# Cosine product of the rotation: one DVE instruction of 1024 columns in place of four POOL instructions of 256

**Profiler page.** How to read it: one execution, slowest core, us unless ns; L and a number is a source line. 1 busy time by engine, 2 the same in 40 slices (tenths; PEclk the granted TensorE clock), 3 DMA queues, 4 the chain that set the end, 5 groups by cost and what they waited for, 6 DMA issues and landing times.

```text
span 916.1 us, 22380 instructions
## 1 busy us (share of the span) xinstructions
PE 794.8 (87%) x8130; PEld 498.4 (54%) x8130; DVE 743.8 (81%) x2009; ACT 433.7 (47%) x929; POOL 522.4 (57%) x698
## 2 busy tenths in 40 slices
PE   3777888785989898989989998989898989989895
PEld 2656656573555465545555555555555645555553
DVE  1488888886698888888888898888888888888775
ACT  3388888833344343434443434444443434343441
POOL 4146676656366564657574655556565557574642
PEclk9799999995899997999999999999997999999998
DMA  9111122102000000000101000000000000000000
GB/s 271 37 32 52 48 58 56 51 24 58 1 13 25 13 25 13 25 12 25 32 6 36 12 25 13 25 12 25 13 25 12 25 13 25 20 17 25 2 13 12
DMA packets 31580, 28.10 MB, mean 31 GB/s; under 512 B 1360, under 2 KB 25968, under 8 KB 31472
## 3 DMA queue, kind: packets, MB, share of 16 engines
q1 hardware_dynamic: 29696, 20.98, 8.5%
q10 hardware_dynamic: 1776, 5.70, 2.0%
HBM read 18.29 MB, written 8.39 MB: 29 GB/s over the span
## 4 chain that ended last, share of the span: by engine, by line
PE 57%; POOL 13%; DVE 11%; issue 10%; ACT 8%; DMA 0%; POOLq 0%; DVEq 0%; ACTq 0%
PE bank L1211 11%; PE bank L1114 10%; POOL t L1450 6%; PE bank L1088 5%; PE bank L1159 5%; PE bank L1139 4%; PE bank L1153 4%; POOL pat L1419 3%; DVE acc L1664 3%; PE bank L1126 2%; DVE ms L1548 2%; PE bank L1169 2%; PE bank L1219 2%; ACT kTm L694 2%; DVE pT L853 2%
## 5 line engine op out<-in xcount | busy, mean ns | idle before, releaser
L1419 POOL TENSOR_SCALAR_AFFINE_SELECT pat<-pat 128x512 f32<-128x512 f32 x256 | 207.1, 834 | 206.1 <-ACT pat L1333 206.0
L1333 ACT ACTIVATE pat<-bank 128x512 f32<-128x512 f32 x256 | 138.8, 593 | 176.1 <-PE bank L1114 173.6
L1664 DVE SCALAR_TENSOR_TENSOR acc<-bank,w,acc 128x128 f32<-128x128 f32 x448 | 156.8, 350 | 24.6 <-PE bank L1211 10.9
L1211 PE MATMUL bank<-mexp,y1T 128*128 128x512 f32 x256 | 158.5, 704 | 8.3 <-DVE acc L1664 8.3
L1114 PE MATMUL bank<-qm,b_kT 32*32 32x512 f32 (+3 forms) x2048 | 145.5, 447 | 13.7 <-ACT pat L1333 12.0
L1211 PEld LDWEIGHTS bank<-mexp,y1T 128*128 128x128 f32 x256 | 43.3, 206 | 73.8 <-issue 32.9
L1351 ACT ACTIVATE zT<-bank 128x128 f32<-128x128 f32 x64 | 17.7, 277 | 131.3 <-PE bank L1159 131.3
L1153 PEld LDWEIGHTS bank<-fqT,state 128*128 128x128 f32 x480 | 64.2, 199 | 28.0 <-issue 27.9
L1159 PE MATMUL bank<-pat,vm 128*32 128x128 f32 x2048 | 70.0, 278 | 0.0
L1139 PEld LDWEIGHTS bank<-qkv,fk 128*128 128x128 f32 x480 | 61.5, 200 | 7.7 <-issue 7.7
L1139 PE MATMUL bank<-qkv,fk 128*128 128x128 f32 x480 | 64.2, 283 | 0.0
(11 more groups left out here) (152 smaller groups left out, 1594.5 us busy)
## 6 DMA issues: line engine op xcount, KB each, us to landing
xs<-x_dram SPq DMA_DIRECT2D x16, 256.0 KB
y_scratch<-y SPq DMA_DIRECT2D x16, 256.0 KB
b_xs<-x_dram SPq DMA_DIRECT2D x16, 256.0 KB, 3.2
b_y<-y_scratch SPq DMA_DIRECT2D x16, 256.0 KB, 2.8
out_dram<-outs SPq DMA_DIRECT2D x16, 256.0 KB, 2.4
w1T<-w1T_dram ACTq DMA_DIRECT2D x4, 512.0 KB, 11.7
w<-w_dram ACTq DMA_DIRECT2D x4, 512.0 KB, 13.2
pack_weights<-pack_weights_dram ACTq DMA_DIRECT2D x1, 634.0 KB, 7.8
```

The source lines that it names most:

```text
L1211: nc.tensor.matmul(to[:], y1T[b.parity][:, c * P:(c + 1) * P], mexp[:, half * 512:(half + 1) * 512], start=True, stop=True)\
L1333: nc.scalar.activation(pat[c % 2][:, g * GA:(g + 1) * GA, :].rearrange("p j q -> p (j q)"), S_BANKS[k][:], ACT.Square, scale=1.0 / DA).the ...
L1419: nc.gpsimd.affine_select(out=heads, in_=heads, compare_op=ALU.is_ge, fill=zero, base=0, pattern=[[0, GA], [1, P]], channel_multiplier=-1) ...
L1664: nc.vector.scalar_tensor_tensor(out=acc[e % 2][:, c, :], in0=src[:, k * D:(k + 1) * D], scalar=w[b.parity][:, c, e:e + 1], in1=prior, op0 ...
```

**Starting point.**

| | us |
|---|---|
| median of three runs | 919.17 (918.85 to 920.47) |
| the profiled execution | 917.81, span 916.1 |
| PE busy | 794.8 (87%) |
| DVE busy | 743.8 (81%) |
| POOL busy | 522.4 (57%) |
| ACT busy | 433.7 (47%) |

**Task.**

```
def _apply_rope(x, cos, sin):
    x_even = x[..., 0::2]
    x_odd = x[..., 1::2]
    x_rot = jnp.stack([-x_odd, x_even], axis=-1).reshape(x.shape)
    return x * cos + x_rot * sin
q = _apply_rope(_rmsnorm(q, norm_w), cos, sin)
k = _apply_rope(_rmsnorm(k, norm_w), cos, sin)
scores = jnp.einsum('bqhd,bkhd->bhqk', q, k)
pattern = jnp.square(scores / D_HEAD) * causal
z = jnp.einsum('bhqk,bkhd->bqhd', pattern, v).reshape(B, S, D_MODEL)
return x + z @ Wo.T * SCALE
```

**Change tried.**

`pool_cos` is gone from POOL's list and `dve_cos` stands in DVE's, straight behind the sine product. It writes the same `t1` by one instruction. The masks `pool_mask(b, 3, ...)` now follow `pool_mask(b, 2, 1)` directly on POOL.

```
@@ gpsimd, before the loop
         prep.tables_in(pool)
-        squared.pool_cos(b0)
         squared.pool_xxn(b0)
@@ vector, before the loop
         soft.shift(s15, dve)
+        squared.dve_cos(b0)
         squared.dve_rope(b0)
@@ signals
-        va=1, ra=1, rb=1, rc=1, rr=1, qn=1, t1=TT, t2=2, qr=1, qd=2, qT=1, qm=GA, kT=1,
+        va=1, ra=1, rb=1, rc=1, rr=1, qn=1, t1=1, t2=2, qr=1, qd=2, qT=1, qm=GA, kT=1,
@@
-    def pool_cos(b):
-        pool.wait_ge(s["qn"].sem, s["qn"].by(b))
-        pool.wait_ge(s["qr"].sem, s["qr"].by(b.prev()))
-        for c in range(TT):
-            nc.gpsimd.tensor_tensor(t1[:, c], qn[:, c], rope[:, 0, c, :].unsqueeze(1).broadcast_to([P, H2, DA]), ALU.mult).then_inc(s["t1"].sem, 1)
@@ pool_body
         pool_mask(b, 2, 1, zero)
-        if more:
-            pool_cos(n)
         pool_mask(b, 3, 0, zero)
@@
+    def dve_cos(b):
+        dve.wait_ge(s["qn"].sem, s["qn"].by(b))
+        dve.wait_ge(s["qr"].sem, s["qr"].by(b.prev()))
+        nc.vector.tensor_tensor(t1[:], qn[:], rope[:, 0].unsqueeze(2).broadcast_to([P, TT, H2, DA]), ALU.mult).then_inc(s["t1"].sem, 1)
@@ dve_body
             dve_qn(n)
             dve_swap(n)
+            dve_cos(n)
         dve_expert(b, 2, 0, T("y2a"))
         if more:
             dve_gate_sum(n)
             dve_rope(n)
         dve_expert(b, 2, 1, T("y2b"))
```

More of the change, by code:

```diff
@@ L1444, in pool_newton @@
         nc.gpsimd.tensor_tensor(rr[:], rc[:], r0[:], ALU.mult).then_inc(s["rr"].sem, 1)
[L1446 to L1450, removed]
     def pool_xxn(b):
@@ L1786, in squared_attention_and_experts @@
     phase.pool_newton = pool_newton
-    phase.pool_cos = pool_cos
+    phase.dve_cos = dve_cos
     phase.pool_rstd2 = pool_rstd2
```

**After the run.** The kernel now needs 2.3% more time.

The changed kernel took 939.40 us (median of four runs, 938.46 to 939.74), the kernel before 919.01 us beside it (median of four, 913.22 to 920.47). The ratio is 1.0232, with a 95% interval of 1.0188 to 1.0277: the change costs about 20 us. The profiled span grew from 916.1 to 937.4 us.

A forecast was written before the change was run, and what follows sets the result against it. PE was taken to wait for DVE's qr and the emptying of y2b. Per batch 1.6 - 0.32 - 0.4, about 0.85 us, over 15 or 16 batches gave 13 us: 919 + 13 = 932 us, range 924 to 940.

The forecast's parts named there:

- What bounds the kernel there: Second stage, each batch: PE waits for POOL's four products, then DVE's qr and the four accumulations emptying y2b.
- The price of the instruction: On DVE ahead of qr: one added instruction of 1024 columns, taken as 1.6 us from qr (1.57) and qn (1.63).
- The relief of the sine products: DVE's two sine products, 2.15 us together, could fall 0.8 us; with masks moving up beside them, about half, 0.4 us.
- The sum a batch: On the path to qr: 1.6 less 0.32 us is 1.28, less 0.4 us relief, about 0.85 us added a batch.
- At most 0.32 us a batch from taking the products off POOL: At qr: removing 3.68 us of POOL products returns at most DVE's 0.32 us idle time; the rest nobody waits for.
- PE's part of a batch as of fixed length: PE runs almost without a gap to the same point of the next batch, so hardly any added time is absorbed.
- The time: Whole kernel: 932 us, about 13 us over 919, range 924 to 940 us.
- no relief at all: Case where DVE's sine products get no faster: 1.28 us a batch, about 939 us.
- The direction: Whole kernel: slower, chance 0.88; faster 0.06; within 0.2% 0.06.

**Why the loss was larger than predicted.**

The main cause of the 20.4 us (919.0 to 939.4) is that the one DVE instruction stands on the path to `qr` (the rotated q and k, the sum of the cosine and the sine product, for which PE waits), and that it costs its full length and the wait for a POOL instruction besides: 1.65 us, of which 1.21 is its own. The stretch from `ms` (DVE's sum of squares, with which the normalizing of a batch's q and k begins) to the end of the four accumulations that empty `y2b` (one use of a PSUM bank, for which PE waits too) grew from 13.01 to 14.14 us in each batch, 1.13 x 15 = 17 us. With two of POOL's causal masks held back until the product was done, and nothing else changed, the kernel took 916.1 us; with the product left out altogether, 891.1 us.

- **What bounds the kernel there: right.** The prediction had PE waiting for `qr` and for the emptying of `y2b`. PE's waits for `qr` rose from 37.9 to 55.1 us.
- **The price of the instruction: right in size.** The prediction took 1.6 us from two neighbours of the same width on DVE, `qr` and `qn` (the normalized q and k); the instruction took 1.65. What it did not see is that the neighbours' 1.57 and 1.63 us held a wait for a POOL instruction already: with no mask ahead of them `qn` takes 1.22 us and `qr` 1.23.
- **The relief of the sine products: wrong in size, and the step that failed.** The prediction expected the two sine products on DVE to get half of the 0.8 us back that POOL's products had cost them, 0.4 us. They got 0.11 us (2.15 to 2.04). The masks that moved up on POOL were counted as a half burden; they were nearly a whole one, since in these traces a product of DVE waits for the POOL instruction that has begun, and that was a mask of 0.63 us in place of a POOL product of 0.71 us at its shortest. With the two masks held, the second sine product went from 1.11 to 0.68 us.
- **The sum a batch.** Predicted was the product, 1.6, less the 0.32 us that DVE had waited for POOL's last product, less the relief, 0.4: about 0.85 us. Measured: 1.56 from the start of the product to the next instruction, less the wait of 0.32, less 0.10 that the product began sooner after the sine products' start, 1.14 us. The 0.3 us between, which is the missing relief, is 4 us of the 7 that were missing. The rest of a batch, from the emptied `y2b` to the next `ms`, which is PE's part, added about 0.13 us (mean 30.09 to 30.22), another 2 us. About 1 us lies ahead of the first place that the change touches: the first `qn` began at 207.47 us in place of 206.24, and at 206.5 to 206.9 in the four variants of the changed kernel, so most of this part is spread and not the change.
- **At most 0.32 us a batch from taking the products off POOL: wrong.** With the product on neither engine the kernel took 891.1 us, 27 us less than before, 1.9 us a batch. `ms` to `y2b` took 12.25 us in place of 13.01, because `qr` began 0.40 us earlier and had itself been waiting for a mask (1.57 to 1.23), and PE kept its full clock behind the shorter wait in all but one of fourteen batches. The prediction treated PE's part of a batch as of fixed length.
- **The time.** 939.4 us lies at the upper edge of the range of 924 to 940 (the measured ratio of 1.0232, applied to the 919.17 us that the prediction started from, gives 940.5), where the prediction had put no relief at all. That the two agree so closely is luck in part: there was 0.10 us of relief a batch, and PE's part added about as much. The direction, the path and the order of size held.

How the turns look: in the changed kernel DVE's `qn` and POOL's mask began within 0.1 us of each other, the mask took 0.63 us and `qn` 1.63; the next mask took 1.61 us, and so on in strict alternation through all four DVE instructions. The Trainium skill, page "SBUF — State Buffer", section "Who interferes with whom", has a rule for this: a DVE instruction with two SBUF inputs contends with a GpSimd instruction that reads SBUF, and the shared port pair, the only thing they contend for, is an exclusive lock. This case agrees: the accumulations, which read one operand from PSUM, took about 0.35 us each with and without a POOL product beside them, while `qn`, with both operands in SBUF, took 1.63 us beside masks and 1.22 without.

What stays open: two of the fourteen batches of before took 45.6 us where the others took 41.7 to 43.1, with the same DVE stretch of 13.01 us and a lower granted clock for longer. Which batches get such a clock was not tried. The thirteen later runs of the kernel before spread from 915.3 to 922.8 us, with a mean granted clock of 0.935 in the shortest and 0.926 in the longest, so a few us of any one time here go with the clock. Open too is why the changed kernel and the one with the product moved behind the next four accumulations both settle at batches of 44.37 us, though their DVE stretches differ by 0.59 us. The split of the 20 us between the DVE stretch and PE's part says where the time lies, and not what either would be worth alone.

**What to carry to other kernels.**

When an instruction moves from POOL to DVE, look at what moves up on POOL into its place: if DVE's neighbours there read two SBUF operands, each pays for a POOL instruction that stands beside it, and a product that looks like 1.2 us is 1.6. Read the price of an instruction from its shortest run and its usual run, and ask what stood beside each. One wait on POOL ahead of two masks that had slack was worth 23 us here (939.4 to 916.1); the same wait one mask pair earlier, where PE waits for the masks, cost all of it again (939.8).

**What the hardware showed that was not expected.**

DVE and POOL did not share time in proportion: as long as both had such instructions to run, they alternated one instruction each. So two sine products of 512 columns waited twice (0.68 to 1.00 and 1.11 us) where one product of 1024 waited once (1.21 to 1.65).

PE's granted clock made small differences large or none. In the changed kernel, with a wait for `qr` of 2.88 us, the clock fell to 0.50 (1.2 GHz) during the wait, and the next expert turn, two matmul instructions, took 2.07 us. In the kernel without the product, with a wait of 1.00 us, it stayed at 1.00 (2.4 GHz) in all but one of fourteen batches, and the same two took 1.13. A wait of 1.75 us, before the change, went with either: in one batch the clock fell as the wait ended (between 605.1 and 606.1 us), in the batch ahead of it only later, between 564.1 and 565.1, when the wait had ended at 562.7. A cut of 1.89 us on DVE, by leaving the product out, shortened a batch by 3.5 us (44.37 to 40.85), and one of 0.59 us, by moving the product behind the next four accumulations, left it at 44.37.
